# RWKV attention and a ternary feed-forward on one core: V's projection in three 16-bit products, K's mixing moved, u's high part read in place, row sums by transposes

## The chip, the cores and the metric

One core of one Trainium2 chip. The metric is the time of one execution on the device in microseconds; the lower the better. The core's engines are TensorE (PE, with its weight loads shown apart as PEld), VectorE (DVE), ScalarE (ACT), GpSimd (POOL) and SyncE (SP, which issues the DMAs).

## The reference

The input is hidden, 8 sequences x 2048 tokens x 256 channels, in f32. Attention, per channel:

```python
shifted = hidden moved by one token
k_in = hidden * mix_k + shifted * (1 - mix_k)      # likewise v_in, r_in
k, v, r = k_in @ Wk, v_in @ Wv, sigmoid(r_in @ Wr) # 256 x 256 each
# a scan over tokens with a running maximum mx:
out = (exp(mx - m) * num + exp(k + tf - m) * v) / (exp(mx - m) * den + exp(k + tf - m))
x = layernorm(hidden + (r * out) @ Wo)
```

Then the feed-forward: layer norm with gain and bias, a 256 x 1024 product with ternary weights, the exact gelu (u below), a layer norm over the 1024, a 1024 x 256 product with ternary weights, and a last layer norm of x plus that.

## The kernel before

The tokens are cut into 32 blocks of 512 (TOK), four to a sequence; a block has four groups (q) of 128 tokens. Channels lie on partitions in two halves (c or h, KC = 2); the 1024 hidden units are eight chunks (f, FC = 8). Everything is one software pipeline written out by hand: in step i the engines work on block i's scan, on block i-1's attention output, first norm and up projection, and on block i-2's down projection; block i-3 gets its last norm. Each engine has its own list of calls per step, in the order in which it runs them, and semaphores tie the lists together. 28 of the steps (i = 3 to 30) hold all stages.

TensorE's list in a full step: att(i-1), the attention output (L287); kvr(i, 1), the second half of K, V and R (L261), f32, where each product takes two passes; down(i-2), for each q eight chunks of three 16-bit products u_hi x w2_hi, u_hi x w2_lo, u_lo x w2_hi (L333); square_rows, which sums the squares of u into four 32-row bands of the V bank (L299); turn_h, eight transposes (L278); sums, which adds up those bands with a one-column product per q (L309); kvr(i+1, 0); up(i-1), in three rotating banks (L318). A chunk f of up waits for the gelu of chunk f-3. down's chunk 4 of q = 0 waits for the second u_lo.

VectorE's list (L823): low_u (u_lo = u - u_hi, in two halves), residual, row statistics, wkv_a (the running maximum, L649), z_part and z_stats for the block three back, density (the scan of the denominator, L660), steps_of_v (dv), gate_arg, mix (mixed for the next block's K, V and R, L709), gaps (a scan), low_h, wkv_c, wkv_a of the next block's first half, stream.

ScalarE's list (L585): high_u (u_hi, a 16-bit copy of u), squares, values, clamps (ReLUs of dlt), gates (tanh), copy_down 0 (a q of the down result out of its bank, L514), a table load, weights (the exponential that density needs, L467), copy_down 1, ln_den (the logarithm, L478), a second table load, copy_down 2 and 3, copy_rows (L482), persists, gammas, high_h, copy_sums (L488), z_end, values and gates of the next block, eight gelus with a high_u among them.

GpSimd: the token differences (diffs, behind the second u_lo), the small arithmetic of the norms (rs_ln1, rs_ln2, rs_ln3) and norm_h. SyncE loads and stores whole blocks ahead of time.

## Time and profile before

| | us |
|---|---|
| median of 3 runs (1220.55 to 1223.31) | 1221.22 |
| the profiled execution | 1221.55 |
| its span | 1219.8 |
| PE busy | 1152.0 (94%) |
| DVE busy | 1068.3 (88%) |
| ACT busy | 986.8 (81%) |
| POOL busy | 443.8 (36%) |

Busy is a union of an engine's instructions; matmuls are pipelined and overlap, so the distance from one start to the next tells more of them than their own time. In the rows below times are us from the span's start, or ns where a column is a mean of one; a bracket gives the idle time of the engine ahead of the row and what ended it. A row with xN merges N instructions that follow one another. The steps are told apart by their first attention product on PE: 117.91, 153.41, ... 1117.75, 1154.37.

### The profile page before, as it was taken

The numbers are of one execution on the slowest core, as the hardware profiler recorded it, in microseconds if no ns is written. First come the engines' busy times: TensorE is split into PE (matmuls) and PEld (weight loads), VectorE is DVE, ScalarE is ACT, GpSimd is POOL, SyncE is SP. The second block draws the span as 40 slices with busy tenths as digits, with TensorE's granted clock in tenths as the row PEclk, the third lists the DMA queues.
The fourth block names the chain that finished last, engine by engine and source line by source line (L and its number), as shares of the span: only waits on it lengthen the run. The fifth ranks groups of instructions, "written<-read, shape, count | busy, mean of one in ns | idle before, by whom it ended". The sixth has DMA issues, their size and how long they took to land.

```text
span 1219.8 us, 18417 instructions
## 1 busy us (share of the span) xinstructions
PE 1152.0 (94%) x6466; PEld 717.1 (59%) x6466; DVE 1068.3 (88%) x1693; ACT 986.8 (81%) x1304; POOL 443.8 (36%) x684
## 2 busy tenths in 40 slices
PE   5499999999999999999999999999999999999874
PEld 2356566655656665565666566666656666665553
DVE  6898999999999999999989999998999999999642
ACT  4587888898888889888888888888888888898853
POOL 2102443323444433344443334434333443423222
PEclk9699999999999999999999999999999999999888
DMA  8010101111110111111011111111111111100000
GB/s 280 1 35 18 36 19 52 53 52 53 49 39 18 53 52 53 53 40 44 22 53 53 52 52 36 41 29 53 53 52 53 35 34 36 35 19 18 18 18 35
DMA packets 47084, 54.83 MB, mean 45 GB/s; under 512 B 3600, under 2 KB 38544, under 8 KB 46992
## 3 DMA queue, kind: packets, MB, share of 16 engines
q1 hardware_dynamic: 46992, 53.66, 14.5%
q8 instruction: 51, 0.84, 0.3%
q14 instruction: 41, 0.34, 0.1%
HBM read 36.88 MB, written 16.78 MB: 44 GB/s over the span
## 4 chain that ended last, share of the span: by engine, by line
PE 86%; DVE 3%; issue 2%; ACT 2%; POOL 1%; ACTq 0%; POOLq 0%; DVEq 0%
PE kvr_ps L274 25%; PE row_ps L345 9%; PE row_ps L349 9%; PE row_ps L347 9%; PE up_ps L327 9%; PE up_ps L329 9%; PE row_ps L295 8%; PE kvr_ps L305 4%; PE kvr_ps L314 2%; PE up_ps L284 2%; ACT L610 0%; DVE e L682 0%; DVE u_lo L727 0%; ACT u_hi L525 0%; ACT proj L518 0%
## 5 line engine op out<-in xcount | busy, mean ns | idle before, releaser
L274 PE MATMUL kvr_ps<-mixed,wkvr 128*128 128x512 f32 x768 | 350.8, 600 | 17.3 <-DMA wkvr<-in_L_attn_Wr 10.4
L345 PE MATMUL row_ps<-w_hi,u_hi 128*128 128x257 f16 x1024 | 282.5, 276 | 6.8 <-DVE u_lo L727 6.2
L349 PE MATMUL row_ps<-w_hi,u_lo 128*128 128x257 f16 x1024 | 280.0, 273 | 0.0
L347 PE MATMUL row_ps<-w_lo,u_hi 128*128 128x256 f16 x1024 | 278.1, 272 | 0.0
L274 PEld LDWEIGHTS kvr_ps<-mixed,wkvr 128*128 128x128 f32 x768 | 141.7, 191 | 182.5 <-issue 163.3
L913 POOL TENSOR_TENSOR diff<-xT 128x1024 f32<-128x1024 f32 x32 | 60.6, 1895 | 445.5 <-DVE u_lo L727 425.8
L327 PE MATMUL up_ps<-hT_hi,w_tern 128*128 128x512 bf16 x512 | 195.6, 382 | 4.9 <-DVE hT_lo L721 4.8
L329 PE MATMUL up_ps<-hT_lo,w_tern 128*128 128x512 f16 x512 | 195.5, 382 | 0.0
L499 ACT ACTIVATE u<-up_ps,b1f 128x512 f32<-128x512 f32 x256 | 168.4, 687 | 26.0 <-PE up_ps L329 20.1
L727 DVE TENSOR_TENSOR u_lo<-u,u_hi 128x2048 f16<-128x2048 f32 x64 | 145.4, 2272 | 18.5 <-ACT u_hi L525 18.5
L663 DVE TENSOR_TENSOR_SCAN hist<-e,hist 128x512 f32<-128x512 f32 x64 | 87.4, 1404 | 59.2 <-ACT e L469 59.2
L295 PE MATMUL row_ps<-wo,rwkv 128*128 128x256 f32 x512 | 118.2, 385 | 18.2 <-DVE rwkv L698 18.2
L715 DVE SCALAR_TENSOR_TENSOR mixed<-diff,tcol,xT 128x512 f32<-128x512 f32 x192 | 132.3, 744 | 0.1
L525 ACT ACTIVATE u_hi<-u 128x2048 bf16<-128x2048 f32 x64 | 121.9, 1905 | 2.9
L295 PEld LDWEIGHTS row_ps<-wo,rwkv 128*128 128x128 f32 x512 | 98.8, 193 | 35.8 <-issue 19.0
L532 ACT ACTIVATE usq<-u 128x2048 f32<-128x2048 f32 x64 | 118.2, 1893 | 0.0
L345 PEld LDWEIGHTS row_ps<-w_hi,u_hi 128*128 128x128 bf16 x1024 | 99.6, 97 | 28.9 <-issue 10.1
L347 PEld LDWEIGHTS row_ps<-w_lo,u_hi 128*128 128x128 bf16 x1024 | 101.4, 99 | 22.6 <-issue 9.9
L349 PEld LDWEIGHTS row_ps<-w_hi,u_lo 128*128 128x128 f16 x1024 | 98.7, 96 | 15.3
L480 ACT ACTIVATE hist<-hist 128x1024 f32<-128x1024 f32 x32 | 33.9, 1060 | 84.0 <-DVE hist L663 84.0
L327 PEld LDWEIGHTS up_ps<-hT_hi,w_tern 128*128 128x128 bf16 x512 | 50.4, 99 | 71.1 <-DVE hT_lo L721 13.3
L654 DVE TENSOR_TENSOR_SCAN hist<-td,hist,kvr_ps 128x512 f32<-128x512 f32 x64 | 81.8, 1277 | 9.2 <-PE kvr_ps L274 5.7
(113 smaller groups left out, 1917.9 us busy)
## 6 DMA issues: line engine op xcount, KB each, us to landing
x_tok<-in_hidden SPq DMA_DIRECT2D x32, 512.0 KB, 3.9
out<-z_tok SPq DMA_DIRECT2D x32, 512.0 KB, 3.2
xT<-in_hidden_by_channel SPq DMA_DIRECT2D x48, 256.5 KB, 4.5
xT<-in_hidden_by_channel SPq DMA_DIRECT2D x16, 256.0 KB, 4.3
u<-in_L_ffn_w SPq DMA_DIRECT2D x1, 1024.0 KB, 8.1
usq<-in_L_ffn_w SPq DMA_DIRECT2D x1, 1024.0 KB, 10.6
wkvr<-in_L_attn_Wk SPq DMA_DIRECT2D x1, 256.0 KB, 2.9
wkvr<-in_L_attn_Wv SPq DMA_DIRECT2D x1, 256.0 KB, 3.1
```

Of the source, the lines that this page charges most:

```text
L274: m = pe.matmul(kvr_ps[:, w, :], wkvr[:, w, c, h * P:(h + 1) * P], mixed[:, w, c, :], start=(c == 0), stop=(c == KC - 1))
L295: m = pe.matmul(row_ps[:, g, q * H:(q + 1) * H], rwkv[:, c, t], wo[:, c, :], start=(c == 0), stop=(c == KC - 1))
L327: pe.matmul(up_ps[:, f % UP, :], w1_tern[:, c, f * P:(f + 1) * P], hT_hi[:, c, :], start=(c == 0), stop=False)
L329: m = pe.matmul(up_ps[:, f % UP, :], w1_tern[:, c, f * P:(f + 1) * P], hT_lo[:, c, :], start=False, stop=(c == KC - 1))
L345: pe.matmul(row_ps[:, q % 2, 0:H + 1], u_hi[:, f, t], w2_hi[:, f, :], start=(f == 0), stop=False)
L347: pe.matmul(row_ps[:, q % 2, 0:H], u_hi[:, f, t], w2_lo[:, f, :], start=False, stop=False)
L349: m = pe.matmul(row_ps[:, q % 2, 0:H + 1], u_lo[:, f, t], w2_hi[:, f, :], start=False, stop=(f == FC - 1))
L499: act.activation(u[:, f, :], up_ps[:, f % UP, :], ACT.Gelu, bias=b1f[:, f:f + 1]).then_inc(u_done, 1)
L525: act.activation(u_hi[:, f, :], u[:, f, :], ACT.Copy).then_inc(hi_done, 1)
L532: act.activation(usq[:, f, :], u[:, f, :], ACT.Square).then_inc(usq_done, 1)
L715: v.scalar_tensor_tensor(out=mixed[:, w, c, :], in0=diff[:, c, :], scalar=tcol[:, 2 + w, c:c + 1], in1=xT[:, j, c, 0:TOK], op0=ALU.mult, o ...
L727: v.tensor_tensor(u_lo[:, f, :], u[:, f, :], u_hi[:, f, :], ALU.subtract).then_inc(lo_done, 1)
```

## The change

From block 2 on, V's projection no longer multiplies f32 by f32. The weight is split once into wvr_hi and wvr_lo (f16), the mixed input into mixed_hi, which is the upper 16 bits of mixed read in place as bf16 with a step of 4 bytes, and mixed_lo (f16, written by the new mix_lows on VectorE). Per half there are two products hi x hi, two lo x hi, and after a wait for mix_lows two hi x lo. u_hi is likewise no longer written but read in place; high_u goes, and gelus now wait for the down projection of the block before in place of u_lo's subtraction. The four one-column products of sums become four transposes, whose result holds a copy of each band; copy_sums takes one column in 32 and GpSimd adds the four bands in two more steps. The rest is order: on VectorE K's mixing goes ahead of density, dv behind the mixing, low_h ahead of gaps; on ScalarE copy_down 1 goes ahead of the exponential, copy_rows ahead of copy_down 3, high_h ahead of persists, copy_sums ahead of gammas; on TensorE the fourth block of down goes behind square_rows.

```diff
+        mixed_lo = sb("mixed_lo", [P, 1, KC, TOK], F16)   # wvr_hi, wvr_lo: [P, 1, KC, H], F16
-        u_hi = sb("u_hi", [P, FC, TOK], BF16)
+        u_hi = u[:].rearrange("p c t -> p (c t)").bitcast(BF16).rearrange("p (c t s) -> p c t s", c=FC, s=2)[:, :, :, 1]
+        mixed_hi = mixed[:].rearrange("p w c t -> p (w c t)").bitcast(BF16).rearrange("p (w c t s) -> p w c t s", w=3, c=KC, s=2)[:, :, :, :, 1]
 # TensorE, kvr
+                    if w != 1 or i < 2:
                         ... the f32 products
+                    else:
+                        if n == 2 * KC:
+                            pe.wait_ge(wvr_done, 1)
+                        for c in range(KC):
+                            o, hi, lo = slice(h * P, (h + 1) * P), wvr_hi[:, w - 1, c], wvr_lo[:, w - 1, c]
+                            pe.matmul(kvr_ps[:, w, :], hi[:, o], mixed_hi[:, w, c, :], start=(c == 0), stop=False)
+                            pe.matmul(kvr_ps[:, w, :], lo[:, o], mixed_hi[:, w, c, :], start=False, stop=False)
+                        if h == 0:
+                            pe.wait_ge(mix_lo_done, i - 1)
+                        for c in range(KC):
+                            m = pe.matmul(kvr_ps[:, w, :], wvr_hi[:, w - 1, c, h * P:(h + 1) * P], mixed_lo[:, w - 1, c, :], ...)
 # TensorE, sums
-                    m = pe.matmul(kvr_ps[:, SUM_BANK, q:q + 1], sqrow[:, q * P:(q + 1) * P], ones[:, 0:1], ...)
+                    m = pe.transpose(kvr_ps[:, SUM_BANK, q * P:(q + 1) * P], sqrow[:, q * P:(q + 1) * P], ident[:])
 # TensorE, step
-                    down(i - 2, 0, Q)
+                    down(i - 2, 0, 3)
                     square_rows(i - 2)
+                    down(i - 2, 3, Q)
 # ScalarE, copy_sums and gelus; high_u and its calls go
-                act.activation(sq_tok[:], kvr_ps[:, SUM_BANK, 0:Q], ACT.Copy, scale=1.0 / 32)
+                groups = kvr_ps[:, SUM_BANK, :].rearrange("p (q g r) -> p q g r", q=Q, g=4)[:, :, :, 0]
+                act.activation(sq_tok[:], groups, ACT.Copy)
-                    act.wait_ge(lo_done, 2 * i)
+                    act.wait_ge(down_ready, Q * i)
 # ScalarE, step
                     copy_down(i - 2, 0)
+                    copy_down(i - 2, 1)
                     act.preload_act_table_set("natural_log_exp_and_others")
                     weights(i)
-                    copy_down(i - 2, 1)
                     ln_den(i)
                     act.preload_act_table_set("gelu_and_others")
                     copy_down(i - 2, 2)
+                    copy_rows(i - 2)
                     copy_down(i - 2, 3)
-                    copy_rows(i - 2)
-                    persists(i)
-                    gammas(i)
                     high_h(i - 1)
+                    persists(i)
                     copy_sums(i - 2)
+                    gammas(i)
                     ...
-                    gelus(i - 1, 0, 5)
-                    high_u(i - 1, 0)
-                    gelus(i - 1, 5, FC)
+                    gelus(i - 1, 0, FC)
 # VectorE
+            def mix_lows(i, w):
+                v.wait_ge(mix_done, 6 * i + 2 * (w + 2))
+                v.tensor_tensor(mixed_lo[:, w], mixed[:, w + 1], mixed_hi[:, w + 1], ALU.subtract)
 # VectorE, low_u
-                v.wait_ge(hi_done, 2 * i + part + 1)
+                v.wait_ge(u_done, FC * i + FC // 2 * (part + 1))
+                    v.wait_ge(down_ready, Q * i)
 # VectorE, step (i >= 2)
-                    density(i)
-                    steps_of_v(i, j)
                     mix(i + 1, (j + 1) % JT, 0, 1)
+                    density(i)
+                    mix(i + 1, (j + 1) % JT, 1, 2)
+                    mix_lows(i + 1, 0)
                     gate_arg(i)
-                    mix(i + 1, (j + 1) % JT, 1, 3)
+                    mix(i + 1, (j + 1) % JT, 2, 3)
+                    steps_of_v(i, j)
+                    low_h(i - 1)
                     gaps(i)
-                    low_h(i - 1)
                     wkv_c(i, j)
 # GpSimd, rs_ln2: two more 4-wide steps
+                g.tensor_tensor(sq_pair[:], sq_tok[:, :, 0:2], sq_tok[:, :, 2:4], ALU.add)
+                g.tensor_tensor(rs2[:, 3, :], sq_pair[:, :, 0], sq_pair[:, :, 1], ALU.add)
 # once, in step 1: ScalarE, then GpSimd
+                act.activation(wvr_hi[:], wkvr[:, 1:2], ACT.Copy)
+                g.tensor_tensor(wvr_lo[:], wkvr[:, 1:2], wvr_hi[:], ALU.subtract)
```

In the two tail steps TensorE's and ScalarE's orders stay, without high_u.

## Rows read from the trace of the kernel before

**Rows 1.** The chain of waits that ended last, by engine, share of the span.

```profile
PE 86%; DVE 3%; issue 2%; ACT 2%; POOL 1%; ACTq 0%; POOLq 0%; DVEq 0%
```

**Rows 2.** Windows: the full steps, two stretches of the end; us, busy by engine, PEclk.

```profile
117.91:1117.75 999.84, 992.58 (x5601) 617.88 (x5601) 920.80 (x1464) 851.35 (x1121) 392.74 (x588) 1.00 0.15 43
...
1145.00:1150.00 5.00, 5.00 (x12) 1.72 (x13) 4.93 (x9) 2.27 (x4) 2.60 (x4) 0.50 0.29 105
...
1184.00:1192.70 8.70, 4.87 (x33) 2.98 (x31) 4.58 (x2) 8.59 (x9) 4.71 (x7) 1.00 0.00 0
```

**Rows 3.** Timeline of TensorE in one full step: start us, us, what.

```profile
403.00 3.62 PE L295 MATMUL row_ps<-wo,rwkv 128*128 128x256 f32 x16
406.45 5.31 PE L274 MATMUL kvr_ps<-mixed,wkvr 128*128 128x512 f32 x12
411.60 0.27 PE L345 MATMUL row_ps<-w_hi,u_hi 128*128 128x257 f16 x1
...
422.29 1.92 PE L305 MATMUL kvr_ps<-usq,ones 128*32 128x512 f32 x16
...
425.14 1.05 PE L314 MATMUL kvr_ps<-ones,sqrow 128*128 128x1 f32 x8
...
431.77 0.38 PE L327 MATMUL up_ps<-hT_hi,w_tern 128*128 128x512 bf16 x1
```

**Rows 4.** Timeline of VectorE: the same step, and the last full one's beginning.

```profile
406.72 0.69 DVE L733 TENSOR_TENSOR x_tok<-row_ps,x_tok 128x512 f32<-128x512 f32 x1 [0.24 <-PE row_ps L295]
...
418.76 2.77 DVE L663 TENSOR_TENSOR_SCAN hist<-e,hist 128x512 f32<-128x512 f32 x2 [1.83 <-ACT e L469]
421.57 1.23 DVE L670 TENSOR_TENSOR e<-vh 128x1024 f32<-128x1024 f32 x1
422.71 1.41 DVE L715 SCALAR_TENSOR_TENSOR mixed<-diff,tcol,xT 128x512 f32<-128x512 f32 x2
...
439.33 2.28 DVE L727 TENSOR_TENSOR u_lo<-u,u_hi 128x2048 f16<-128x2048 f32 x1
...
1118.52 2.28 DVE L727 TENSOR_TENSOR u_lo<-u,u_hi 128x2048 f16<-128x2048 f32 x1
...
1123.87 2.26 DVE L727 TENSOR_TENSOR u_lo<-u,u_hi 128x2048 f16<-128x2048 f32 x1
```

**Rows 5.** Timeline of ScalarE in the step of rows 3.

```profile
415.12 0.39 ACT L518 ACTIVATE proj<-row_ps 128x257 f32<-128x257 f32 x1
...
416.82 1.91 ACT L469 ACTIVATE e<-e 128x2048 f32<-128x2048 f32 x1
...
421.57 1.06 ACT L480 ACTIVATE hist<-hist 128x1024 f32<-128x1024 f32 x1 [2.57 <-DVE hist L663]
...
425.29 1.06 ACT L503 ACTIVATE hist<-dlt 128x1024 f32<-128x1024 f32 x1 [0.20 <-DVE dlt L675]
...
429.77 2.07 ACT L537 ACTIVATE z_tok<-z_tok,rs 128x256 f32<-128x256 f32 x4
...
432.89 1.49 ACT L499 ACTIVATE u<-up_ps,b1f 128x512 f32<-128x512 f32 x2
```

**Rows 6.** Groups of weight loads, mean ns of one: the f32 load.

```profile
L274 PEld LDWEIGHTS kvr_ps<-mixed,wkvr 128*128 128x128 f32 x768 | 141.7, 191 | 182.5 <-issue 163.3 <-DMA wkvr<-in_L_attn_Wr 10.4 <-DVE mixed L715 7.2
```

**Rows 7.** Timelines of the start and the end, all engines.

```profile
98.14 2.46 DVE L663 TENSOR_TENSOR_SCAN hist<-e,hist 128x512 f32<-128x512 f32 x2 [5.20 <-ACT e L469]
...
1133.36 2.48 DVE L663 TENSOR_TENSOR_SCAN hist<-e,hist 128x512 f32<-128x512 f32 x2 [1.83 <-ACT e L469]
...
1144.96 0.61 PE L327 MATMUL up_ps<-hT_hi,w_tern 128*128 128x512 bf16 x1 [4.35 <-DVE hT_lo L721]
...
1154.37 3.62 PE L295 MATMUL row_ps<-wo,rwkv 128*128 128x256 f32 x16
...
1188.40 1.91 ACT L525 ACTIVATE u_hi<-u 128x2048 bf16<-128x2048 f32 x1
...
1190.34 2.29 DVE L727 TENSOR_TENSOR u_lo<-u,u_hi 128x2048 f16<-128x2048 f32 x1 [1.51 <-ACT u_hi L525]
...
1192.69 0.28 PE L345 MATMUL row_ps<-w_hi,u_hi 128*128 128x257 f16 x1 [2.23 <-DVE u_lo L727]
```

More of the change, by code:

```diff
@@ L272, in kvr @@
                         pe.wait_ge(used, n)
-                    for c in range(KC):
-                        m = pe.matmul(kvr_ps[:, w, :], wkvr[:, w, c, h * P:(h + 1) * P],
-                                      mixed[:, w, c, :], start=(c == 0), stop=(c == KC - 1))
+                    if w != 1 or i < 2:
+                        for c in range(KC):
+                            m = pe.matmul(kvr_ps[:, w, :], wkvr[:, w, c, h * P:(h + 1) * P],
+                                          mixed[:, w, c, :], start=(c == 0), stop=(c == KC - 1))
+                    else:
[7 more added lines that the diff above has]
+                            pe.wait_ge(mix_lo_done, i - 1)
+                        for c in range(KC):
+                            m = pe.matmul(kvr_ps[:, w, :], wvr_hi[:, w - 1, c, h * P:(h + 1) * P], mixed_lo[:, w - 1, c, :],
+                                          start=False, stop=(c == KC - 1))
                     m.then_inc(ready, 1)
@@ L518, in copy_down @@
                 act.activation(proj[:, q, :], row_ps[:, q % 2, 0:H + 1], ACT.Copy).then_inc(proj_done, 1)
-            def high_u(i, part):
-                f = slice(part * FC // 2, (part + 1) * FC // 2)
-                if later(i):
-                    act.wait_ge(down_ready, Q * i)
-                act.wait_ge(u_done, FC * i + FC // 2 * (part + 1))
-                act.activation(u_hi[:, f, :], u[:, f, :], ACT.Copy).then_inc(hi_done, 1)
             def squares(i, part):
@@ L573, in tail_step @@
                     copy_rows(i - 2)
-                    gelus(i - 1, 3, 5)
-                    high_u(i - 1, 0)
-                    gelus(i - 1, 5, 6)
+                    gelus(i - 1, 3, 6)
                     copy_sums(i - 2)
@@ L602, in step @@
                     copy_down(i - 2, 0)
+                if here(i - 2):
+                    copy_down(i - 2, 1)
                 if here(i):
@@ L605, in step @@
                     weights(i)
-                if here(i - 2):
-                    copy_down(i - 2, 1)
                 if here(i):
@@ L612, in step @@
                     copy_down(i - 2, 2)
+                    copy_rows(i - 2)
                     copy_down(i - 2, 3)
-                    copy_rows(i - 2)
-                if here(i):
-                    persists(i)
-                    gammas(i)
                 if here(i - 1):
@@ L621, in step @@
                     high_h(i - 1)
+                if here(i):
+                    persists(i)
                 if here(i - 2):
                     copy_sums(i - 2)
+                if here(i):
+                    gammas(i)
                 if here(i - 3):
@@ L838, in step @@
                     mix(i + 1, (j + 1) % JT, 0, 3)
+                if at(i, 1):
+                    mix_lows(2, 0)
                 if at(i, 0):
@@ L847, in step @@
                     bias_consts()
-                if here(i):
-                    density(i)
-                    steps_of_v(i, j)
                 if here(i + 1) and not (at(i, 0) or at(i, 1)):
@@ L853, in step @@
                 if here(i):
+                    density(i)
+                if here(i + 1) and not (at(i, 0) or at(i, 1)):
+                    mix(i + 1, (j + 1) % JT, 1, 2)
+                if here(i + 1) and not (at(i, 0) or at(i, 1)):
+                    mix_lows(i + 1, 0)
+                if here(i):
                     gate_arg(i)
                 if here(i + 1) and not (at(i, 0) or at(i, 1)):
-                    mix(i + 1, (j + 1) % JT, 1, 3)
+                    mix(i + 1, (j + 1) % JT, 2, 3)
+                if here(i):
+                    steps_of_v(i, j)
                 if at(i, 0):
@@ L860, in step @@
                     centre_w2()
+                if here(i - 1):
+                    low_h(i - 1)
                 if here(i):
                     gaps(i)
-                if here(i - 1):
-                    low_h(i - 1)
                 if here(i):
```

40 lines of the change are left out of this document (25 added, 15 removed).

## The prediction

> **What bounds the kernel now.** I read the chain of waits first: TensorE holds 86% of it [rows 1]. Then the windows by stage: in the 28 full steps from 117.91 to 1117.75 us TensorE is busy 992.58 of 999.84 us at granted clock 1.00, VectorE 920.80, ScalarE 851.35 [rows 2]. So a step takes 35.71 us and TensorE has no gap worth naming; VectorE has 2.8 us of idle a step. Then the timelines of one such step, 403.00 to 438.68 us. TensorE: 16 passes of the attention output (3.45 us to the next row), 12 passes of K, V and R (5.15, so 0.429 each), 96 products of the down projection (411.60 to 422.29, 0.111 each), squares, transposes, sums, the other half of K, V, R, and 32 products of the up projection (431.77 to 438.68, 0.216 each) [rows 3]. VectorE: its one long idle stretch, 1.83 us, is ahead of the density scan, for ScalarE's exponential; 0.24 us more is for the attention output [rows 4]. ScalarE: two table loads a step, one on each side of the logarithm; only the first copy of the down projection's rows stands between the gates and the exponential [rows 5].
>
> TensorE has 35.7 us of work a step, VectorE 33. A cut on TensorE of more than 1 us therefore meets VectorE, or a ring of waits through several engines. What matters is which ring.
>
> **The change, part by part.**
>
> *V as three 16-bit products.* Half a projection was 2 f32 products of 2 passes, 4 x 0.429 = 1.72 us; now it is 6 products of 512 columns at 0.216 [rows 3], 1.29 us. TensorE gains 0.42 per half, 0.85 a step. The first two blocks stay in f32. The price is mix_lows on VectorE: one 1024-element subtraction, 1.14 us to the next start [rows 4], plus an estimated 0.1 because it waits for the instruction just ahead: 1.24. Splitting the weight happens once, in the idle of the second step (on ScalarE and GpSimd): nothing on the path.
>
> *Operands with a step of 4 bytes* (mixed_hi as moving, u_hi as stationary operand). The trace shows no 16-bit operand read so. As moving operand: at best 0.216, at worst the pace of an f32 pass, 0.429 [rows 3]; 4 of the 6 products, so 0 to +0.85 per half. As weights: at best hidden under a 0.111 product as now, at worst the 0.191 of an f32 weight load [rows 6], on 64 of 96 products: 0 to +5 us a step. For the VectorE subtractions 0 is the low end, and the high end is unknown; f32 input of the same element count gives 2.28 for 2048 [rows 4], and I take that. I take the low ends throughout: the bytes that have to be fetched per element are not more than an f32 operand's, and only the pace is in doubt. A gain is excluded, since the pace per column is that of packed 16-bit operands at best. The Trainium skill, "SBUF — State Buffer", section on the DMA port swizzle (its note on cachelines), says that a 16-bit operand may step up to 8 elements for free; by that the cost is zero. No run here shows it yet.
>
> *Sums by transposes.* 8 passes of one column, 1.05 us [rows 3], become 4 transposes: about half, 0.5 us less. Two more 4-wide GpSimd steps stand in the second norm; its result is wanted a step later, so they are hidden except at the very end (0.5 us).
>
> *u_hi in place.* ScalarE loses two conversions of 1.91 us a step [rows 7]. In full steps nothing waits for them (VectorE's u_lo follow one another without idle for them [rows 4]), so this is worth 0 there; it pays at the end. The new wait of gelus on all of down(i-1) is met long before: up comes after down in TensorE's order. Its cover gone would cost no more than 0.7, one gelu.
>
> *K's mixing ahead of the density scan* fills 1.33 of VectorE's 1.83 idle. SP's and GpSimd's queues keep their orders; the differences that mixing needs come from GpSimd right behind the second u_lo, one stage ahead of it.
>
> *The copies.* This I take for the part that decides. copy_down 1 moves ahead of the table load and the exponential. It waits for the second block of down rows. Behind it on ScalarE are queued the table load, the exponential, the logarithm, the second load, copy_rows, high_h, the gelus; for the exponential waits density, for the rest nearly everyone. Two rings close through it.
>
> Ring 1 (VectorE, TensorE, ScalarE). Let T be the start of a step's first u_lo. The second u_lo ends at T + 7.61 (1118.52 to 1123.87 + 2.26, a step without idle) [rows 4]. TensorE picks up 0.06 later (1190.34 + 2.29 to 1192.69 at the end [rows 7]): half of the first block and all of the second, 36 products, 35 x 0.111 + 0.27 = 4.16 [rows 3]. Then copy, table load, exponential: 415.12 to 416.82 + 1.91 = 3.61 [rows 5], with 0.07 for two hand-overs. Density starts at T + 15.5. From there to the next T: 439.33 - 418.76 = 20.57 [rows 4], 20.5 in steps that don't reset the state, less K's mixing 1.33, plus 1.24: 20.45. A step takes at least 36.0, where 35.71 stands now.
>
> Ring 2 (ScalarE, TensorE). From the end of the second down block: 0.04 + 3.61 + 0.03, density 2.77 and 0.04. Then the logarithm, the load, two copies, copy_rows, persists, gammas, high_h, copy_sums, in another order but the same set: 421.57 to 429.77, less 0.20 idle [rows 5], 8.00. z_end, values, gates to the first gelu: 3.12, of which up to 0.2 may be waiting; gelu 0.7. That frees the bank for the fourth up product. TensorE: 20 x 0.216 = 4.32, attention output 3.45, K, V, R 5.15 - 0.42, 48 down products 5.5 [rows 3], and 0.06. Sum 36.2 to 36.4. The other way round, through copy_rows, the transposes, K, V, R and up, is about 0.4 shorter. So TensorE stands idle some 1.6 us ahead of the sums, and VectorE ahead of density again.
>
> I take 36.15 a step, between the rings' ends: 28 x 0.44 = +12.3 us.
>
> *Start.* In the second step dv now stands behind gate_arg, which waits for the logarithm: 1.1 us of new idle on VectorE, which leads there. In the third the copy ahead of the exponential costs 0.7 more (density began at 98.14, after 5.20 idle [rows 7]): +2.
>
> *End.* In the last full step density begins at 1133.36, up at 1144.96 after 4.35 idle and at half clock (0.61 for a product), and the last attention output at 1154.37, 21.0 after density [rows 7]. Now low_h is ahead of gaps and up starts some 7.4 after density; the first gelu ends at 2.5 + 8.0 + 2.0 + 0.7 = 13.2, five chunks more make 17.6: -3.4. Then the conversions that u_lo waited for go: that of 1188.40, 1.91, and part of the one ahead of it, -2.2; for the block before, by the same measure with a residual between, an estimate of -1.4. The sums give 0.3 and the two GpSimd steps take 0.5. Together -7.
>
> Sum: +12.3 + 2 - 7 = +7.3 on the span of 1219.8: 1227.1. The execution took 1.75 more than its span, and the median of the runs is 0.33 under it: 1228 us.
>
> **The rivals.**
>
> *The copy finds its rows ready (not slower).* If ScalarE reaches copy_down 1 later than TensorE ends the block, the move costs one copy, 0.4. Then density is at 35.68 - 20.57 + 0.4 less the 0.24 [rows 4] that the attention output no longer costs, T + 15.2, and a step takes 35.65: -2, +1 to +2, -7, so 1214 us. For it: the two meet within 0.5 us, copy_down 0 ending near T + 11.6 and the block at T + 11.9. Against it: TensorE can't begin the second half of block 0 before u_lo. It decides if u_lo ends 0.3 us earlier, and if ring 2 is shorter than summed.
>
> *TensorE's saving arrives.* 0.85 + 0.5 is off its 35.7; VectorE then bounds, without its idle of 1.83 and 0.24 and with the 1.24, at 34.8 a step (35.7 - 2.1 + 1.2). 28 x -0.9 - 5 gives 1191 us. For it: TensorE is the bound in every view. Against it: it needs the exponential 1 us earlier than ScalarE's order allows.
>
> *The 4-byte step costs.* With moving operands at f32's pace the half on ring 2 loses 0.85 and the other half, about 0.4 covered, another 0.4: 28 x 1.25 on the forecast, 1263 us; with slow weights far more. For it: no row. Against it: nothing but the bytes.
>
> *The clock falls.* TensorE's new idle is followed by transposes. After 4.35 us of idle the clock stood at 0.50 [rows 2, 7], with a gap of 2.23 between 1184 and 1192.7 it stayed at 1.00 [rows 2, 7]. If it fell each step, 12 products at 0.43 for 0.216 are 2.5 us: 1298 us. The Trainium skill, "TensorE: Matmul & The Clock Gate", part 4 (PE-mode transpose), says that transposes don't count as busy the way matmuls do, which speaks against four more of them beside a gap; in full steps here eight of them run at 1.00.
>
> **How the numbers follow.** Forecast 0.52; copy ready 0.22; TensorE's saving 0.08; 4-byte step 0.14; clock 0.04. The forecast's own range, with 36.0 to 36.4 a step and the end worth 5 to 9: 1222 to 1238. For 8 in 10 I reach down to the first rival and a little up towards the third: 1211 to 1247. A measurement of this kernel tells about 0.2% (2.4 us) from no change. Slower: 0.74 of the forecast, and rivals three and four: 0.56. Same: 0.14. Faster: 0.30.
>
> **What would show it.** Right: ScalarE idle ahead of the second copy, put down to the down products; VectorE again idle 1 to 1.6 us ahead of density; TensorE idle over 1 us ahead of the sums' transposes; full steps of 36.0 to 36.4; V products near 0.216; the end shorter by about 7. Wrong: full steps under 35.6, or no wait at the second copy; V's strided products at 0.4; granted clock under 1.00 in the full steps.

## The result, and the profile after

| us | before | after |
|---|---|---|
| median (lowest to highest, 4 runs each) | 1221.47 (1220.55 to 1223.31) | 1228.65 (1227.03 to 1230.14) |
| span of the profiled execution | 1219.8 | 1225.2 |
| start of the span to the density scan of step 3 | 133.51 | 137.27 |
| from there to the density scan of step 31, 28 steps on | 999.85 | 1008.37 |
| from there to the end | 86.44 | 79.56 |

The ratio is 1.0056, 95% interval 1.0041 to 1.0071: slower by 0.6%. (Step 31 is the one whose scan the prediction calls that of the last full step; the 28 full ones are 3 to 30.) By the three parts of the span: start +3.8, 28 full steps +8.5 (36.01 us each where 35.71 stood), end -6.9, sum +5.4.

The page of the changed kernel, its busy times and its chain of waits by engine:

```profile
PE 1111.7 (91%) x6395; PEld 686.7 (56%) x6458; DVE 1097.3 (90%) x1723; ACT 876.7 (72%) x1241; POOL 625.1 (51%) x749
...
PE 66%; ACT 20%; issue 8%; DVE 4%; POOL 2%; DMA 0%; SPq 0%; ACTq 0%; POOLq 0%; DVEq 0%
```

TensorE is 40 us less busy than before and ScalarE 110, and the kernel is slower. In the chain TensorE went from 86% [rows 1] to 66%, and ScalarE from 2% to 20%: the path now leaves TensorE every step. The windows (full steps, then the end; us, busy of PE, PEld, DVE, ACT, POOL, granted clock) say the same: 956.42 busy of 1008.40 where it was 992.58 of 999.84 [rows 2], with the clock at 1.00.

```profile
119.98:1128.38 1008.40, 956.42 (x5546) 589.85 (x5601) 947.39 (x1493) 753.51 (x1064) 556.22 (x644) 1.00 0.14 43
1145.64:1225.20 79.56, 53.08 (x361) 34.99 (x356) 39.20 (x75) 39.31 (x62) 26.61 (x48) 0.89 0.08 27
```

One full step of the changed kernel. ScalarE's timeline answers to [rows 5]: copy 1 waits 0.60 for the second block of down products, and the table load and the exponential are queued behind it.

```profile
420.32 0.39 ACT L539 ACTIVATE proj<-row_ps 128x257 f32<-128x257 f32 x1
421.31 0.39 ACT L539 ACTIVATE proj<-row_ps 128x257 f32<-128x257 f32 x1 [0.60 <-PE row_ps L368]
421.71 1.28 ACT L617 ACT_TABLE_LOAD   x1
423.00 1.91 ACT L489 ACTIVATE e<-e 128x2048 f32<-128x2048 f32 x1
```

VectorE's answers to [rows 4]: with K's mixing ahead of it the density scan still waits 1.53, and the first u_lo returns after 36.11.

```profile
409.12 2.28 DVE L743 TENSOR_TENSOR u_lo<-u 128x2048 f16<-128x2048 f32 x1
...
424.95 2.69 DVE L673 TENSOR_TENSOR_SCAN hist<-e,hist 128x512 f32<-128x512 f32 x2 [1.53 <-ACT e L489]
...
445.23 2.28 DVE L743 TENSOR_TENSOR u_lo<-u 128x2048 f16<-128x2048 f32 x1
```

TensorE's answers to [rows 3]: products that read every second 16-bit number follow at 0.22 to 0.23 us (412.92, 413.15, 413.37, 413.60) where packed ones take 0.216 [rows 3]; the four transposes take 0.50 to the next row (430.97 to 431.47) where eight one-column passes took about 0.9; and there is a pause of 1.63 ahead of them. The weight load in the last line is the fourth up chunk's, held 0.62 by the first gelu.

```profile
412.92 0.39 PE L290 MATMUL kvr_ps<-mixed,wvr_lo 128*128 128x512 bf16 x1
413.15 0.39 PE L289 MATMUL kvr_ps<-mixed,wvr_hi 128*128 128x512 bf16 x1
413.37 0.39 PE L290 MATMUL kvr_ps<-mixed,wvr_lo 128*128 128x512 bf16 x1
413.60 0.59 PE L294 MATMUL kvr_ps<-mixed_lo,wvr_hi 128*128 128x512 f16 x2
...
430.97 0.66 PE L334 MATMUL kvr_ps<-ident,sqrow 128*128 128x128 f32 x4 [1.63 <-ACT sqrow L506]
...
439.24 0.10 PEld L346 LDWEIGHTS up_ps<-hT_hi,w_tern 128*128 128x128 bf16 x1 [0.62 <-ACT u L520]
```

### The profile page after: what moved, and what is told of

Read it like the earlier page. It is cut to its first block, busy times and chain, and to the rows that moved or that the text cites. A ratio compares the mean times of both kernels' runs of the same rounds, so it can differ in the third digit from the quotient of the medians.

```text
span 1225.2 us, 18400 instructions
## 1 busy us (share of the span) xinstructions
PE 1111.7 (91%) x6395; PEld 686.7 (56%) x6458; DVE 1097.3 (90%) x1723; ACT 876.7 (72%) x1241; POOL 625.1 (51%) x749
## 4 chain that ended last, share of the span: by engine, by line
PE 66%; ACT 20%; issue 8%; DVE 4%; POOL 2%; DMA 0%; SPq 0%; ACTq 0%; POOLq 0%; DVEq 0%
PE kvr_ps L282 10%; PE row_ps L364 9%; PE row_ps L315 9%; PE row_ps L368 9%; PE row_ps L366 9%; PE up_ps L346 6%; PE up_ps L348 6%; PE kvr_ps L325 5%; ACT z_tok L551 4%; ACT hT_hi L496 3%; ACT dlt L532 2%; ACT hist L524 2%; ACT proj L539 2%; PE kvr_ps L290 2%; ACT u L520 1%
## 5 line engine op out<-in xcount | busy, mean ns | idle before, releaser
L364 PE MATMUL row_ps<-w_hi,u 128*128 128x257 f16 x1024 | 282.7, 276 | 1.9 <-DVE u_lo L743 1.8
L366 PE MATMUL row_ps<-w_lo,u 128*128 128x256 f16 x1024 | 278.1, 272 | 0.0
L282 PE MATMUL kvr_ps<-mixed,wkvr 128*128 128x512 f32 x528 | 252.4, 603 | 9.5 <-DMA wkvr<-in_L_attn_Wr 9.5
L743 DVE TENSOR_TENSOR u_lo<-u 128x2048 f16<-128x2048 f32 x64 | 145.5, 2273 | 11.3 <-ACT u L520 11.1
L282 PEld LDWEIGHTS kvr_ps<-mixed,wkvr 128*128 128x128 f32 x528 | 96.5, 192 | 94.7 <-issue 78.7
L315 PE MATMUL row_ps<-wo,rwkv 128*128 128x256 f32 x512 | 117.3, 383 | 20.1 <-DVE rwkv L708 20.1
L673 DVE TENSOR_TENSOR_SCAN hist<-e,hist 128x512 f32<-128x512 f32 x64 | 84.3, 1357 | 48.1 <-ACT e L489 48.1
L364 PEld LDWEIGHTS row_ps<-w_hi,u 128*128 128x128 bf16 x1024 | 99.6, 97 | 48.8 <-issue 33.2
L961 POOL TENSOR_SCALAR hn<-x_tok,rs 128x256 f32<-128x256 f32 x128 | 115.2, 912 | 7.7 <-POOL rs L953 7.7
L366 PEld LDWEIGHTS row_ps<-w_lo,u 128*128 128x128 bf16 x1024 | 101.4, 99 | 22.1 <-issue 9.9
L484 ACT ACTIVATE e<-dlt 128x512 f32<-128x512 f32 x64 | 40.1, 626 | 88.2 <-DVE dlt L667 88.2
L346 PEld LDWEIGHTS up_ps<-hT_hi,w_tern 128*128 128x128 bf16 x512 | 50.2, 98 | 82.2 <-ACT u L520 20.1
```

Source lines behind the costliest of these rows:

```text
L282: m = pe.matmul(kvr_ps[:, w, :], wkvr[:, w, c, h * P:(h + 1) * P], mixed[:, w, c, :], start=(c == 0), stop=(c == KC - 1))
L315: m = pe.matmul(row_ps[:, g, q * H:(q + 1) * H], rwkv[:, c, t], wo[:, c, :], start=(c == 0), stop=(c == KC - 1))
L346: pe.matmul(up_ps[:, f % UP, :], w1_tern[:, c, f * P:(f + 1) * P], hT_hi[:, c, :], start=(c == 0), stop=False)
L364: pe.matmul(row_ps[:, q % 2, 0:H + 1], u_hi[:, f, t], w2_hi[:, f, :], start=(f == 0), stop=False)
L366: pe.matmul(row_ps[:, q % 2, 0:H], u_hi[:, f, t], w2_lo[:, f, :], start=False, stop=False)
L743: v.tensor_tensor(u_lo[:, f, :], u[:, f, :], u_hi[:, f, :], ALU.subtract).then_inc(lo_done, 1)
```

## The experiments

All in one table; a step is the distance between the density scans of steps 3 and 31, over 28. In the edits that follow, "..." marks lines left out. The kernel before ran beside each group of them, and the ratio is to that.

| variant | us | ratio, interval | step |
|---|---|---|---|
| after | 1228.65 | 1.0056, 1.0041 to 1.0071 | 36.01 |
| 1 after, copy 1 back | 1207.95 | 0.9889, 0.9871 to 0.9906 | 35.24 |
| 2 after, K's mixing back | 1255.97 | 1.0281, 1.0266 to 1.0297 | 36.87 |
| 3 after, copies 0 and 1 behind | 1274.28 | 1.0432, 1.0417 to 1.0448 | 37.50 |
| 4 after, V in f32 | 1232.21 | 1.0092, 1.0076 to 1.0108 | 36.18 |
| 5 as 1, V in f32 | 1185.44 | 0.9702, 0.9686 to 0.9718 | 34.54 |
| 6 after, one-column sums | 1272.02 | 1.0400, 1.0378 to 1.0423 | 37.51 |
| 7 after, 128-column sums | 1232.42 | 1.0081, 1.0062 to 1.0099 | 36.06 |
| 8 before, copy 1 ahead | 1295.85 | 1.0601, 1.0574 to 1.0628 | 38.28 |
| 9 before, u_hi in place | 1217.17 | 0.9962, 0.9949 to 0.9975 | 35.70 |
| 10 after, first lows late | 1227.42 | 1.0041, 1.0026 to 1.0056 | 36.00 |
| 11 as 1, lows on GpSimd | 1189.31 | 0.9737, 0.9722 to 0.9751 | 34.65 |
| 12 as 11, gate late | 1195.06 | 0.9782, 0.9765 to 0.9798 | 34.81 |

**1. Copy 1 back behind the exponential.** ScalarE's list:

```diff
                     copy_down(i - 2, 0)
-                if here(i - 2):
-                    copy_down(i - 2, 1)
                 if here(i):
                     act.preload_act_table_set("natural_log_exp_and_others")
                     weights(i)
+                if here(i - 2):
+                    copy_down(i - 2, 1)
```

> The changed kernel with one move undone: copy_down 1 stands behind the exponential again. Theory (the rings through copy_down 1 set the step): no ring through TensorE reaches density any more. Density then follows dlt of the second half on VectorE, the ReLUs, the gates, copy_down 0, the table load and the exponential, and begins 14.8 us after the step's first u_lo where the trace after has 15.8; a full step takes 35.1 us where it took 36.01, so 28 steps give 25 us: about 1203 us. ScalarE no longer waits 0.6 us for the second down block, TensorE's 1.6 us ahead of the sums shrinks under 1.0. Rival (the split itself, its extra subtraction on VectorE or its products, sets the step): no change against the changed kernel, 1225 to 1231 us.

1207.95 us, 20.7 less than the changed kernel. So this one line decides the sign of the change: with it in its old place the rest is a gain of 1.1%. The density scan's wait is down to 0.54 here, and VectorE is busy 33.94 of a step of 35.19 and waits for nothing else that another engine makes (a row of VectorE's timeline, then the window with its columns as above):

```profile
420.53 2.60 DVE L673 TENSOR_TENSOR_SCAN hist<-e,hist 128x512 f32<-128x512 f32 x2 [0.54 <-ACT e L489]
...
404.04:439.23 35.19, 34.38 (x200) 21.02 (x201) 33.94 (x55) 26.80 (x38) 21.36 (x23) 1.00 0.15 46
```

**2. K's mixing back behind the scan**, which tells the two rings of the prediction apart, since both run through copy 1.

```diff
-                if here(i + 1) and not (at(i, 0) or at(i, 1)):
-                    mix(i + 1, (j + 1) % JT, 0, 1)
                 if here(i):
                     density(i)
                 if here(i + 1) and not (at(i, 0) or at(i, 1)):
-                    mix(i + 1, (j + 1) % JT, 1, 2)
+                    mix(i + 1, (j + 1) % JT, 0, 2)
```

> The changed kernel with K's mixing put back behind the density scan, as it was before the change. Theory: VectorE then idles 2.9 us ahead of the density scan instead of 1.53, and the 1.38 us of mixing delay everything behind the scan, which lies on the ring: 37.2 to 37.5 us a step, 1260 to 1270 us. Rival 1: the wait for the logarithm behind the scan takes part of it in, 36.3 to 36.9 us a step, 1236 to 1254 us. Rival 2: the longer pause costs the clock as well: over 1275 us.

36.87 a step, inside the first rival's range, and 1255.97 us, between that rival and the theory. The move of K's mixing is worth 0.86 a step, not 1.38. Where the rest went shows on TensorE, which here waits for u_lo ahead of the down products in every step (14.7 us in 30 waits over the run):

```profile
392.07 0.28 PE L364 MATMUL row_ps<-w_hi,u 128*128 128x257 f16 x1 [0.41 <-DVE u_lo L743]
```

The sums of TensorE's waits for u_lo, of this variant and then of the changed kernel:

```profile
PE row_ps L364 <- DVE u_lo L743: 14.7, 30, 1.8
PE row_ps L364 <- DVE u_lo L743: 1.8, 1, 1.8
```

In the changed kernel that wait is found once (1.8 us) and no more. The first gelu holds the fourth up product in both (20.1 us in 30 waits there, 21.6 in 31 here), but in the changed kernel nothing is idle between it and copy 1: TensorE's products follow one another from the held one of the step before, at 403.20, to copy 1 at 421.31; the table load, the exponential and density follow at once, and ScalarE works without a pause from the logarithm (427.68) to the first gelu, behind which the next held product starts at 439.24. That is a closed ring of 36.04 us. Three of its rows:

```profile
403.20 0.39 PE L346 MATMUL up_ps<-hT_hi,w_tern 128*128 128x512 bf16 x1
427.68 1.06 ACT L500 ACTIVATE hist<-hist 128x1024 f32<-128x1024 f32 x1 [2.76 <-DVE hist L673]
438.51 2.49 ACT L520 ACTIVATE u<-up_ps,b1f 128x512 f32<-128x512 f32 x4
```

So in the changed kernel ring 2, through the gelu, sets the step, and ring 1, through u_lo, is the shorter one by 0.5 (1.38 - 0.86).

**3. Both copies behind the exponential.**

```diff
-                if here(i - 2):
-                    copy_down(i - 2, 0)
-                if here(i - 2):
-                    copy_down(i - 2, 1)
                 if here(i):
                     act.preload_act_table_set("natural_log_exp_and_others")
                     weights(i)
+                if here(i - 2):
+                    copy_down(i - 2, 0)
+                    copy_down(i - 2, 1)
```

> The changed kernel with copy_down 0 and copy_down 1 both behind the exponential. Theory: density begins 14.4 us after the step's first u_lo, just behind K's mixing, so that VectorE has no idle there; VectorE bounds, a full step takes 34.7 us, about 1191 us in all. TensorE's third down block waits up to 3 us for copy_down 0 and still keeps up (34.2 us of work and wait). Rival (that wait of TensorE for copy_down 0 closes a new ring and takes the gain back): no faster than with copy_down 1 alone moved, 1203 us or more. Rival (the split sets the step): 1225 to 1231 us.

1274.28 us: my theory fell, to the rival that I had given beside it. The third down block needs the bank that copy 0 empties. TensorE waits for it (2.17 to 2.55 in each full step), and what it does next is late for ScalarE's list. TensorE's row of one step:

```profile
437.25 0.39 PE L364 MATMUL row_ps<-w_hi,u 128*128 128x257 f16 x1 [2.51 <-ACT proj L539]
```

But that is half of the loss. In 19 of the 28 steps the granted clock also falls to 0.50 behind that wait, and the third block's products follow at 0.21 to 0.22 us in place of 0.111; such steps take 37.87 to 38.33, the other nine 36.31 to 36.53. Two steps, and a window inside the third block:

```profile
362.34:398.65 36.31, 33.99 (x198) 21.12 (x200) 34.13 (x53) 26.96 (x39) 23.42 (x24) 1.00 0.15 44
398.65:436.95 38.30, 35.64 (x198) 21.93 (x200) 34.15 (x53) 27.07 (x39) 23.37 (x24) 0.96 0.14 42
...
438.00:439.00 1.00, 1.00 (x7) 0.68 (x6) 1.00 (x2) 0.00 (x0) 1.00 (x1) 0.50 0.00 0
```

ScalarE's rows of the second of these steps, where the squares and the fourth block come late; in the first, whose clock holds, the squares don't wait and the copy of the fourth block waits 2.09:

```profile
405.35 0.60 ACT L506 ACTIVATE sqrow<-kvr_ps 128x512 f32<-128x512 f32 x1 [1.44 <-PE kvr_ps L325]
...
408.14 0.39 ACT L539 ACTIVATE proj<-row_ps 128x257 f32<-128x257 f32 x1 [2.19 <-PE row_ps L368]
```

So of the 2.26 a step over variant 1 the bank alone costs 1.13 (36.37, the mean of the nine steps, against 35.24) and the clock the other 1.13; by that estimate the run would take some 1243 us without the clock's fall, still far from 1191. Copy 0 has to stand where it stands; copy 1 must not. The place of each copy is set by what is queued behind it and by who needs its bank.

**4. V in f32 again**, without mix_lows.

```diff
-                    if w != 1 or i < 2:
+                    if True:
...
-                if at(i, 1):
-                    mix_lows(2, 0)
...
-                if here(i + 1) and not (at(i, 0) or at(i, 1)):
-                    mix_lows(i + 1, 0)
```

> The changed kernel with V's projection in f32 for all blocks and without mix_lows (the split of the weight at the start stays, unused). Theory: the second half of V lies on ring 2 and is 0.37 us longer there; ring 1 loses the 1.15 of mix_lows and no longer bounds. A full step takes 36.3 to 36.45 us where it took 36.01: about 1237 us, and VectorE's idle ahead of density grows by over 1 us. Rival (the split's subtraction on VectorE is what makes the changed kernel slow): faster than the changed kernel, 1195 to 1222 us.

36.18 a step, 1232.21 us: the rival is refuted, and the step is a little under the theory's 36.3 to 36.45. The split is worth 3.6 us here, less than TensorE's 0.85 a step by far, as the ring is not TensorE's alone.

**5. V in f32, and copy 1 back.** The edits of 1 and 4 together.

> The changed kernel with copy 1 back behind the exponential and the projection to V in f32 again, without the low part of V's mixing. Theory: with copy 1 out of the ring TensorE and VectorE are both within 1.3 us of the step (34.38 and 33.94 us busy of 35.19). V in f32 takes 1.23 us from VectorE and gives 0.85 us to TensorE, so TensorE's 35.2 us of products are the step: 35.2 to 35.6 us a step, 1208 to 1218 us, no gain or a small loss against the version with copy 1 back alone (1207.95). Rival: VectorE alone sets that version's step, and without the 1.23 us the step falls to 34.2 to 34.6 us, 1180 to 1192 us.

1185.44 us: the rival was right, and by 22 us. Without copy 1's wait, V's split is a loss: it costs VectorE 1.23 a step, and VectorE paces variant 1. My sum had added 0.85 to a busy time of TensorE (34.38) that holds the modelled overlap of its products (an up product's row lasts 0.38, the next one starts 0.216 later, so a pause looks shorter than it is); the true order without a gap takes 34.5. TensorE's timeline of this variant has no wait in a step, only rows that follow one another:

```profile
411.83 1.92 PE L325 MATMUL kvr_ps<-usq,ones 128*32 128x512 f32 x16
...
417.22 0.61 PE L334 MATMUL kvr_ps<-ident,sqrow 128*128 128x128 f32 x4
417.67 5.32 PE L282 MATMUL kvr_ps<-mixed,wkvr 128*128 128x512 f32 x12
```

This is the fastest of all, 3.0% under the kernel before.

**6. One-column sums.** The changed kernel with the sums of before; ScalarE's copy of them and GpSimd's steps are the old ones too.

```diff
-                    m = pe.transpose(kvr_ps[:, SUM_BANK, q * P:(q + 1) * P], sqrow[:, q * P:(q + 1) * P], ident[:])
+                    m = pe.matmul(kvr_ps[:, SUM_BANK, q:q + 1], sqrow[:, q * P:(q + 1) * P], ones[:, 0:1],
+                                  start=True, stop=True)
```

> The changed kernel with the old sums: four one-column products instead of four transposes, and GpSimd's old five-operation tail. Theory: TensorE idles 1.63 us ahead of the sums in the changed kernel, and the 0.4 us that the transposes save is refunded there or further on; the ring through copy 1 does not pass the sums: 36.0 to 36.1 us a step, 1226 to 1231 us, no difference that can be told. Rival: the 0.4 us a step is on the path and comes back in full, 36.4 us a step, 1239 to 1241 us.

1272.02 us, far from both. Windows of 1 us show why (the clock is the third number from the end):

```profile
373.00:374.00 1.00, 0.75 (x7) 0.75 (x7) 1.00 (x2) 1.00 (x4) 0.00 (x0) 1.00 0.00 0
374.00:375.00 1.00, 1.00 (x4) 0.57 (x4) 1.00 (x3) 1.00 (x3) 0.00 (x0) 0.63 0.00 0
375.00:376.00 1.00, 1.00 (x3) 0.40 (x2) 1.00 (x1) 0.97 (x2) 0.00 (x0) 0.50 0.00 0
376.00:377.00 1.00, 1.00 (x3) 0.43 (x2) 1.00 (x3) 1.00 (x3) 0.09 (x1) 0.50 0.00 0
```

TensorE's timeline of the same stretch:

```profile
373.25 1.05 PE L333 MATMUL kvr_ps<-ones,sqrow 128*128 128x1 f32 x8 [1.39 <-ACT sqrow L506]
374.17 3.66 PE L281 MATMUL kvr_ps<-mixed,wkvr 128*128 128x512 f32 x4
```

After a pause of 1.39 and eight one-column passes the granted clock falls to 0.50, and K's four passes take 3.66 where they take 1.88 at 1.00. That is 1.78 on the path, 1.5 of which is seen in the step. It happens in 27 of the 28 full steps. In the one whose clock holds, behind the same pause of 1.39, the step takes 35.88, no more than in the changed kernel, so the old sums cost nothing but the clock:

```profile
968.63:1004.51 35.88, 34.36 (x206) 21.77 (x204) 33.58 (x53) 26.91 (x38) 17.32 (x21) 1.00 0.15 45
```

**7. 128-column sums**, products and not transposes (ScalarE's copy scales them by 1/128).

```diff
-                    m = pe.transpose(kvr_ps[:, SUM_BANK, q * P:(q + 1) * P], sqrow[:, q * P:(q + 1) * P], ident[:])
+                    m = pe.matmul(kvr_ps[:, SUM_BANK, q * P:(q + 1) * P], sqrow[:, q * P:(q + 1) * P], ones[:, 0:P],
+                                  start=True, stop=True)
```

> The changed kernel with its row sums by products of 128 columns (all ones, in f32) in place of the four transposes: neither transposes nor one-column products. Theory: in the variant with one-column sums the granted clock falls to 0.50 behind the pause ahead of the sums (1.39 us) because the eight one-column passes that follow it, 1.05 us long, stream next to nothing; 128-column products stream as the transposes do, so the clock stays at 1.00 and the step is 36.0 to 36.6 us: 1227 to 1245 us. Rival: it is the transposes as such that keep the clock, or the column-sum variant's loss has another cause; the clock falls in each step as there (0.95 over a step) and the time is 1265 to 1285 us.

As forecast: behind a pause of 1.66, longer than in 6, the clock stays at 1.00, in all 28 full steps, and the step is 36.06. TensorE's timeline at the sums:

```profile
399.27 1.16 PE L334 MATMUL kvr_ps<-ones,sqrow 128*128 128x128 f32 x8 [1.66 <-ACT sqrow L507]
400.26 1.88 PE L282 MATMUL kvr_ps<-mixed,wkvr 128*128 128x512 f32 x4
```

The window right behind them:

```profile
400.00:402.00 2.00, 2.00 (x9) 0.95 (x9) 2.00 (x3) 1.97 (x4) 0.00 (x0) 1.00 0.00 0
```

It takes 0.5 more than the transposes (0.99 to the next row) at next to no price, since the pause is there anyway. So what the transposes bring is not their 0.5 us but a clock that holds over the pause which the moved copy makes; it need not be transposes.

**8. The moved copy alone**, in the kernel before.

```diff
+                if here(i - 2):
+                    copy_down(i - 2, 1)
                 if here(i):
                     act.preload_act_table_set("natural_log_exp_and_others")
                     weights(i)
-                if here(i - 2):
-                    copy_down(i - 2, 1)
```

> The kernel before with one part of the change alone: copy_down 1 ahead of the table load and the exponential. Theory: ring 2 in the old order (the sums' copy stands behind persists, gammas and high_h, so R waits for it) takes 37.4 us a step where 35.71 stood: +47 us, about 1268 us, VectorE and TensorE both with idle of over 1 us a step. Ring 1 alone would give 36.0 a step, 1230 us. Rival (the move is harmless, the copy finds its rows ready): 1219 to 1225 us.

1295.85 us where 1268 was forecast. An undisturbed step is 37.40, as summed; but in 12 of the 28 steps the clock falls, behind a pause of 1.63 ahead of the one-column sums, and these take 38.62 or 40.30. Without them the steps would sum to 24.7 us less, 1271 us. The other 16 steps have the same pause of 1.63 ahead of the same sums and keep the clock; why is open. The windows of three steps, of which the first two are disturbed:

```profile
350.40:390.70 40.30, 38.62 (x201) 23.79 (x201) 33.13 (x55) 30.74 (x41) 11.83 (x21) 0.92 0.15 44
390.70:429.32 38.62, 36.94 (x200) 22.74 (x201) 32.66 (x53) 30.62 (x41) 11.83 (x21) 0.96 0.12 38
429.32:466.72 37.40, 35.48 (x200) 22.08 (x201) 32.12 (x52) 30.51 (x41) 11.83 (x21) 1.00 0.14 43
```

TensorE's row ahead of the first fall, inside the first window:

```profile
374.11 1.59 PE L314 MATMUL kvr_ps<-ones,sqrow 128*128 128x1 f32 x8 [1.63 <-ACT sqrow L486]
```

**9. u_hi in place alone**, in the kernel before.

```diff
-                act.activation(u_hi[:, f, :], u[:, f, :], ACT.Copy).then_inc(hi_done, 1)
...
-                    act.wait_ge(lo_done, 2 * i)
+                    act.wait_ge(down_ready, Q * i)
...
-                v.wait_ge(hi_done, 2 * i + part + 1)
+                v.wait_ge(u_done, FC * i + FC // 2 * (part + 1))
+                if later(i):
+                    v.wait_ge(down_ready, Q * i)
```

> The kernel before with one part of the change alone: u's high part read in place from the upper halves of the 4-byte numbers, ScalarE's copies of it gone. Theory: the copies lie off the ring in full steps, so these stay at 35.6 to 35.75 us, and most of the end's 6.9 us comes from here: 4 to 6 us less, 1215 to 1218 us. Rival 1: ScalarE's 2 x 1.9 us matter in the full steps too, which fall to 35.0 to 35.4 us: 1195 to 1210 us. Rival 2: products that read every second 2-byte number are slower, or the gelus wait for the down products: 36 us or more a step, over 1228 us.

1217.17 us, steps of 35.70 as before; from the last full step's density to the end it takes 82.2 (1215.4 - 1133.24) instead of 86.44. ScalarE's 110 us of copies were worth nothing but the 4 at the end.

**10. The first low part late**, behind the density scan of step 1.

```diff
-                if at(i, 1):
-                    mix_lows(2, 0)
...
                     density(i)
+                if at(i, 1):
+                    mix_lows(2, 0)
```

> The changed kernel with the low part of V's mixing of step 1 (one VectorE instruction of 1.21 us) put behind the density scan of that step instead of ahead of it. Theory: GpSimd's four normalisations of block 0 (6.99 us from 58.74 in the changed kernel, 4.02 in the one before and in the variant with V in f32) stand still while VectorE runs an instruction with two inputs from SBUF, and finish only in its pauses; with the pause of 1.1 us ahead of the density scan open again they take about 4.0 us, the density scan of step 2 starts at 98 to 100 us instead of 101.74, and the time falls by 1.5 to 3.5 us: 1225 to 1227 us. Rival: they are slow for their own data or the clock; they stay near 7 us and the time at 1228 to 1229 us.

The start of the changed kernel: four normalisations on GpSimd take 6.99 us, and TensorE waits 3.83 for them.

```profile
58.74 6.99 POOL L961 TENSOR_SCALAR hn<-x_tok,rs 128x256 f32<-128x256 f32 x4 [0.22 <-POOL rs L953]
...
65.88 1.94 PE L304 MATMUL up_ps<-ident,hn 128*128 128x128 f32 x8 [3.83 <-POOL hn L961]
```

VectorE beside them has no pause from 57.06 to 64.99:

```profile
57.06 4.20 DVE L725 SCALAR_TENSOR_TENSOR mixed<-diff,tcol,xT 128x512 f32<-128x512 f32 x6
61.18 1.21 DVE L730 TENSOR_TENSOR mixed_lo<-mixed 128x1024 f16<-128x1024 f32 x1
...
62.45 2.54 DVE L673 TENSOR_TENSOR_SCAN hist<-e,hist 128x512 f32<-128x512 f32 x2
```

With the 1.21 out of there the scan waits 1.12 again, and GpSimd uses that:

```profile
59.93 4.02 POOL L961 TENSOR_SCALAR hn<-x_tok,rs 128x256 f32<-128x256 f32 x4 [0.22 <-POOL rs L953]
...
64.09 1.06 PE L304 MATMUL up_ps<-ident,hn 128*128 128x128 f32 x8 [0.86 <-POOL hn L961]
```

The mechanism holds: the normalisations take the 4.02 that was forecast. Step 2's scan at 101.32 and the 1227.42 us do not quite reach the ranges: from the scan of step 1 to that of step 2 it is 37.69, against 39.29 after and 36.05 before, and of these 1.6 the later start of this execution (63.63 against 62.45) ate most. The time can't be told from the changed kernel's.

**11. The low part on GpSimd**, copy 1 back.

```diff
+            def mix_lows(i, w):                                   # in GpSimd's block, VectorE's removed
+                g.wait_ge(mix_done, 6 * i + 2 * (w + 2))
+                g.tensor_tensor(mixed_lo[:, w], mixed[:, w + 1], mixed_hi[:, w + 1], ALU.subtract).then_inc(mix_lo_done, 1)
...
                     rs_ln3(i - 3)
+                if here(i + 1) and here(i - 1):
+                    mix_lows(i + 1, 0)
```

> The changed kernel with copy 1 back behind the exponential and the low part of V's mixing moved from VectorE to GpSimd, ahead of its row statistics. Theory: VectorE, which sets the step of the version with copy 1 back (35.19 us), loses 1.23 us, TensorE keeps what the split products save against f32 (in the variant with V in f32 it has no pause and sets 34.52): 33.9 to 34.5 us a step, 1165 to 1186 us. Rival: GpSimd and VectorE stand in each other's way, as the normalisations on GpSimd show (2.19 us before, 5.95 with copy 1 back): GpSimd's instruction comes late, or holds VectorE up by its own 1.9 us; 35.0 us or more a step, 1200 us or more.

1189.31 us, 34.65 a step: between the two. 18.6 us better than variant 1, but no better than V in f32. GpSimd's own part ends late, and TensorE waits 0.56 for it:

```profile
423.82 0.60 PE L294 MATMUL kvr_ps<-mixed_lo,wvr_hi 128*128 128x512 f16 x2 [0.56 <-POOL mixed_lo L930]
```

**12. The gate late.** In 11, the low part's products behind R's, gates(i, j, 1) behind the second table load, and copies 2 and 3 behind the sums' copy.

```diff
                     clamps(i, 1)
-                    gates(i, j, 1)
...
                     act.preload_act_table_set("gelu_and_others")
+                    gates(i, j, 1)
...
-                    copy_down(i - 2, 2)
...
-                    copy_down(i - 2, 3)
...
                     copy_sums(i - 2)
+                    copy_down(i - 2, 2)
+                    copy_down(i - 2, 3)
```

> The variant with the low part of V's mixing on GpSimd (34.60 us a step), with two orders changed: TensorE takes the low part's two products behind R's four, where they no longer wait for GpSimd (0.56 us a step there), and ScalarE's gate of the second half (0.52 us) goes from ahead of copy 0, the table load and the exponential to behind the table load back, with copies 2 and 3 behind the sums' copy to make room. Theory: VectorE's own order sets that step (33.0 us of work and 1.6 us of waits, of which 0.54 for the exponential), TensorE's pause for GpSimd is slack; with the gate out of the way the 0.54 goes: 34.0 to 34.3 us a step, 1168 to 1181 us. Rival 1: the moved gate holds up the sums' transposes or the persistences behind it by as much: 34.5 to 34.8 us, 1186 to 1195 us. Rival 2: TensorE was the bound there, and its 0.56 us is what comes back, with or without the gate: 34.0 to 34.1 us with VectorE's wait for the exponential still at 0.5.

1195.06 us, 34.81 a step, the upper edge of rival 1's range, and rival 2 is refuted: TensorE's pause for GpSimd is gone, and nothing came back. But the way was another than rival 1's. ScalarE gets to copy 0 earlier and waits there, for VectorE to have read the rows that it overwrites; the scan's wait stays at 0.54.

```profile
411.15 0.39 ACT L546 ACTIVATE proj<-row_ps 128x257 f32<-128x257 f32 x1 [0.43 <-DVE z_tok L781]
```

So the gate stood in a place where it cost nothing: in 11 too copy 0 starts only 0.04 after VectorE has read those rows (410.37 to 410.41). Whether a second buffer for them would free copy 0 wasn't tried. Why a step is 0.16 longer than in 11 stays open; the later copies 2 and 3 are a candidate that was not taken apart.

## Why the prediction was right, step by step

- *The number*: right to 1 us, and in part by luck. The full steps brought 8.5 us where 12.3 were summed, the start 3.8 where 2; the span came out at 1225.2 for 1227.1, and the median lies 3.5 above it where 1.4 had been added. The mechanism is what the runs bear out.
- *The copies decide*: right, and shown by variant 1. Copy 1 waits 0.60 where the text said that it would, density waits 1.53 (said: 1 to 1.6), TensorE 1.63 ahead of the sums (said: some 1.6). The rival that the copy finds its rows ready is refuted by the 0.60.
- *36.15 a step*: 36.01 measured. Both rings were taken too long. Ring 1 was to be 36.0 at least; variant 2, where it binds at 36.87 with 1.38 more on it, puts it at 35.5. Its failing term is the stretch from density to u_lo, 20.45: variant 2 has 21.32 (399.96 to 421.28), 19.94 without K's mixing. Of these 0.5, 0.3 is the scan itself: I took 2.77 from [rows 4], where it runs beside GpSimd; in [rows 7] and in variant 2 it is 2.46. Ring 2 was to be 36.2 to 36.4 and is the one that binds. From copy 1's start to the first gelu's end it took 17.9 (421.31 to 438.51 + 0.7) where the terms give 18.1 to 18.3: the last stretch, of which I had said that it may hold waiting, did.
- *Start +2*: 3.8. The part that I had summed is 1.64 (36.05 to 37.69 from scan to scan, without the low part's effect). Left out was GpSimd: 1.6 more because its normalisations were held up beside VectorE (variant 10, and variant 4 gives the same 37.69). The text had bounded what each edit does to its own engine, and not what a filled pause on VectorE does to another.
- *End -7*: -6.9. u_hi in place alone gives -4.3 of it (variant 9); the rest belongs to the other edits and was not taken apart.
- *Products with a step of 4 bytes*: 0.225 against 0.216, weights unchanged (97 ns for a w2_hi load on average, before and after). The low end was right but for 0.01 a product, and the rival at 1263 is refuted.
- *Sums by transposes, 0.5 us*: the size was about right (0.50 for four where the old ones took 0.92) and the reason wrong. The value of this edit is the clock: with the old sums the changed kernel takes 43 us more (variant 6). I had seen the danger as transposes behind a pause. In all 28 full steps four of them behind 1.39 to 1.71 us of pause, with K's products right behind, ran at 1.00, so that rival is refuted; one-column matmuls in their place did not keep the clock. The Trainium skill, "TensorE: Matmul & The Clock Gate", part 4, which I quoted for the rival, says that transposes don't count as busy the way matmuls do. No run here decides on that: in step 31, where the transposes (1151.43) stand between two pauses of 1.39, the clock did fall to 0.50.
- *V's split*: its 1.24 on VectorE came as 1.23, and its products at the pace summed. As ring 2 holds the step, it brought 3.6 us; with copy 1 off that ring it costs 22 (variants 1 and 5).

## What to carry to other kernels

When a change takes work from the busiest engine, look first for the wait that the same change puts ahead of a shared, serial step; here one copy of 0.39 us ahead of a table load turned a gain of 1.1% into a loss of 0.6%, and undoing that one line shows it. What an edit is worth depends on the ring that binds: the same split gave 3.6 us under one order of ScalarE and cost 22 under the other, so take parts out again after the order is mended. A pause on the matmul engine can cost more than its length, through the clock: look at the granted clock step by step in every variant, also where a wait seems to explain the time, as in variant 3.

## What the runs showed of the hardware that I had not expected

**The clock behind a pause.** Behind a pause of 1.39 to 1.56 us, eight one-column passes were followed by a granted clock of 0.50 (1.2 GHz) in 27 of the 28 full steps of variant 6, and behind 1.63 in 12 of the 28 of variant 8; transposes or 128-column products in the same place, behind 1.39 to 1.71, left it at 1.00 (2.4 GHz) in all 28. Wide products are no guarantee: in variant 3 down products of 256 columns, behind 2.17 to 2.55, were followed by 0.50 in 19 of 28 steps, and at the end of the kernel before they kept 1.00 behind 2.23 (1192.69). Since equal pauses with equal work behind them went both ways, the runs give no rule that holds for a single step. In the kernel before, the same one-column passes without a pause ahead of them ran at 1.00 [rows 2, 3].

**GpSimd is held up beside VectorE.** The four normalisations take 2.19 us in the full steps of before (4.09 in the first), 3.09 to 5.03 after, and 5.93 to 5.96 with copy 1 back, where VectorE has only 0.54 of pause left ahead of the scan; GpSimd's busy time rose from 444 us in 684 instructions to 625 in 749. Variant 10 shows the cause at the start: with 1.21 us of VectorE's work moved away, 6.99 became 4.02. It goes the other way too: in variant 11 the density scan of step 1, beside GpSimd's subtraction (62.78 to 65.57), took 4.16, against 2.54 in the changed kernel.

```profile
62.49 4.16 DVE L673 TENSOR_TENSOR_SCAN hist<-e,hist 128x512 f32<-128x512 f32 x2 [1.11 <-ACT e L489]
```

The Trainium skill, "SBUF — State Buffer", section "Who interferes with whom", says that a VectorE instruction with two inputs from SBUF contends with a GpSimd instruction that reads SBUF. The mixing, the subtraction and the scan have two such inputs, and the trace agrees (6.99 against 4.02, 4.16 against 2.54).
